# A two-layer graph and attention kernel: another order of work on TensorE and on VectorE

## The diff under test

On TensorE a pair is now: scores, transposes of the probabilities, context, output product, transposed reciprocals, jobs. The output product belongs to the step before. On VectorE the copy of the reciprocals, the second residual, the scaling of the context and the second layer norm's moments stand ahead of the pair's masks, and its variance between them; the first layer norm's `normalise1` stands behind both masks. The lags of these stages grow to fit. GpSimd's four `residual` slots are moved from 8, 10, 12, 14 to 8, 9, 10, 11. The order of the stores of the output among the other transfers is changed too.

```diff
-RINV_LAG, PV_LAG, CTX_LAG, WO_LAG, Y2_LAG, STATS2_LAG, NORM2_LAG = 7, 9, 9, 10, 11, 12, 15
+RINV_LAG, PV_LAG, CTX_LAG, WO_LAG, Y2_LAG, STATS2_LAG, NORM2_LAG = 7, 9, 11, 13, 15, 15, 17
-RESIDUAL_SLOTS, X_WITH_BIAS_SLOTS = (8, 10, 12, 14), (20, 21, 22, 24)
+RESIDUAL_SLOTS, X_WITH_BIAS_SLOTS = (8, 9, 10, 11), (20, 21, 22, 24)
 # transfers
                     stack_group(b - 1, 1, "q")
+                    store((b, -1), 0)
+                    load_mask(b - 1, NT - 1)
                     store((b, -1), 1)
-                    load_mask(b - 1, NT - 1)
-                    store((b, -1), 2)
                 load_adj(b)
                     copy_v(b - 1, 1)
+                    store((b, -1), 2)
                     store((b, -1), 3)
                 load_x(b)
-                store((b, 0), 0)
 # TensorE, context
-                if (n := due(graph, NT, max(step - NT, 0))) is not None:
+                if (n := due(graph, NT, max(step - NT - 1, 0) if step else -1)) is not None:
                     pe.wait_ge(y2_ready, n)
 # TensorE, a pair
                     scores(b, first)
                     scores(b, second)
-                    out_product(b, first)
-                    context(b, second)
                     turn(b, first)
                     turn(b, second)
+                    context(b, second)
+                    out_product(b, second)
                     turn_reciprocals(b, second)
 # VectorE, a pair
+                    copy_reciprocals(b, second)
+                    residual2(b, second)
+                    normalise_context(b, second)
+                    moments2(b, second)
+                    mask_scores(b, first)
+                    variance2(b, second)
+                    mask_scores(b, second)
                     if normalising:
                         normalise1(graph, 0)
-                    mask_scores(b, first)
-                    mask_scores(b, second)
-                    if normalising:
                         normalise1(graph, 1)
                     reciprocals(b, second)
                     widen_reciprocals(b, second)
                     copy_turned(b, first)
-                    moments2(b, first)
-                    variance2(b, first)
-                    copy_reciprocals(b, second)
-                    normalise_context(b, second)
-                    residual2(b, second)
                     normalise2(b, second)
 # GpSimd, a pair
-                    rstd_2(b, 2 * p)
+                    rstd_2(b, 2 * p + 1)
```

## The program it belongs to

```python
def gcn_layer(x, adj, W, b):
    return einsum('bnm,bmh->bnh', adj, einsum('bnf,fh->bnh', x, W)) + b

def gcn(x, adj, W1, b1, W2, b2, W3, b3):
    x = relu(gcn_layer(x, adj, W1, b1))
    x = relu(gcn_layer(x, adj, W2, b2))
    return gcn_layer(x, adj, W3, b3)

def attention(x, adj, Wq, bq, Wk, bk, Wv, bv, Wo, bo):      # 8 heads of 32
    q, k, v = (heads(einsum('bse,fe->bsf', x, W) + b) for W, b in ((Wq, bq), (Wk, bk), (Wv, bv)))
    scores = einsum('bhqd,bhkd->bhqk', q, k) * 32 ** -0.5
    attn = softmax(scores * (adj + adj)[:, None], axis=-1)
    ctx = einsum('bhqk,bhkd->bhqd', attn, v)
    return einsum('bse,fe->bsf', merge(ctx), Wo) + bo

x = layernorm(x + gcn(x, adj, ...))
x = layernorm(x + attention(x, adj, ...))
```

## Where the time went without the edit

| | |
|---|---|
| time, median of 3 runs | 1288.02 us (1287.06 to 1288.63) |
| the profiled execution: time, span | 1291.98 us, 1290.2 us |
| TensorE matmuls busy | 1196.6 us (93%) |
| VectorE busy | 938.0 us (73%) |
| ScalarE busy | 784.6 us (61%) |
| GpSimd busy | 331.5 us (26%) |
| mean granted TensorE clock | 0.977 |
| chain that ended last, by engine | PE 74%, DVE 10%, issue 5%, ACT 4%, POOL 3%, DMA 3% |

### Profiler output for the unedited kernel

How to read it: one execution, slowest core, us unless ns; L and a number is a source line. 1 busy time by engine, 2 the same in 40 slices (tenths; PEclk the granted TensorE clock), 3 DMA queues, 4 the chain that set the end, 5 groups by cost and what they waited for, 6 DMA issues and landing times.

```text
span 1290.2 us, 30353 instructions
## 1 busy us (share of the span) xinstructions
PE 1196.6 (93%) x10706; PEld 1014.4 (79%) x10706; DVE 938.0 (73%) x2607; ACT 784.6 (61%) x1764; POOL 331.5 (26%) x906
## 2 busy tenths in 40 slices
PE   6779999999999998999989999899999999899886
PEld 5667887888788787887878788787887878788764
DVE  3547777777777687777777777777778768777776
ACT  3146666656576566666666566666657656565675
POOL 3203223131322313123131321323132231322121
PEclk9889999989999999999999999999999999999999
DMA  5191855819367391945829276490936729174570
GB/s 175 21 154 56 139 100 77 166 28 148 77 113 134 51 152 53 143 96 86 157 39 148 66 126 121 64 168 27 151 86 107 140 45 153 59 119 71 76 122 18
DMA packets 91589, 130.02 MB, mean 101 GB/s; under 512 B 7336, under 2 KB 42288, under 8 KB 91440
## 3 DMA queue, kind: packets, MB, share of 16 engines
q1 hardware_dynamic: 91440, 128.09, 56.9%
HBM read 44.18 MB, written 8.39 MB: 41 GB/s over the span
## 4 chain that ended last, share of the span: by engine, by line
PE 74%; DVE 10%; issue 5%; ACT 4%; POOL 3%; DMA 3%; SPq 1%; DVEq 0%; ACTq 0%; POOLq 0%
PE job L381 38%; PE turn L504 15%; PE ctx_ps L528 9%; PE score L488 6%; PE ctx_ps L553 3%; DVE masked L707 3%; DVE hids_l L830 2%; ACT probs L605 2%; PE job L460 1%; ACT probsT L591 1%; DVE hids_h L828 1%; DMA q_stack<-q_l 1%; DMA mask<-in_adj 1%; ACT hid L620 1%; POOL rstd L976 1%
## 5 line engine op out<-in xcount | busy, mean ns | idle before, releaser
L605 ACT ACTIVATE probs<-masked,shift 128x512 f32<-128x512 f32 x512 | 368.0, 719 | 245.9 <-POOL shift L943 217.7
L707 DVE CUSTOM_DVE_ANT_0 masked<-score,mask 128x512 f32<-128x512 f32 x512 | 331.4, 685 | 30.3 <-PE score L488 30.1
L591 ACT ACTIVATE probsT<-turn 128x512 f32<-128x512 f32 x384 | 225.0, 586 | 157.8 <-PE turn L504 157.4
L943 POOL TENSOR_SCALAR shift<-rowmax 128x1 f32<-128x1 f32 x512 | 109.8, 216 | 789.4 <-DVE rowmax L707 788.1
L504 PE MATMUL turn<-ident,probs 128*128 128x128 f32 x2048 | 282.2, 281 | 3.3 <-ACT probsT L591 3.2
L504 PEld LDWEIGHTS turn<-ident,probs 128*128 128x128 f32 x2048 | 233.7, 143 | 46.8 <-issue 27.2
L488 PE MATMUL score<-k_stack,q_stack 128*128 128x512 f32 x512 | 174.6, 418 | 44.7 <-DVE rowmax L707 38.3
L528 PEld LDWEIGHTS ctx_ps<-probsT,v_use 128*32 128x32 f32 x4096 | 105.3, 110 | 63.5 <-ACT probsT L591 32.6
L528 PE MATMUL ctx_ps<-probsT,v_use 128*32 128x128 f32 x4096 | 139.4, 277 | 13.9 <-ACT probsT L591 10.4
L488 PEld LDWEIGHTS score<-k_stack,q_stack 128*128 128x128 f32 x512 | 91.0, 196 | 64.1 <-DVE rowmax L707 49.3
L849 DVE TENSOR_TENSOR prod_l<-job,prod_h 128x512 fp32r<-128x512 f32 x96 | 65.1, 688 | 50.5 <-ACT prod_h L630 48.7
(11 more groups left out here) (102 smaller groups left out, 2418.5 us busy)
## 6 DMA issues: line engine op xcount, KB each, us to landing
adj_in<-in_adj SPq DMA_DIRECT2D x16, 1024.0 KB, 6.0
mask<-in_adj SPq DMA_DIRECT2D x64, 256.0 KB, 10.3
k_stack<-k_h SPq DMA_DIRECT2D x64, 256.0 KB, 5.6
k_stack<-k_l SPq DMA_DIRECT2D x64, 256.0 KB, 8.3
q_stack<-q_h SPq DMA_DIRECT2D x64, 256.0 KB, 12.2
q_stack<-q_l SPq DMA_DIRECT2D x64, 256.0 KB, 12.7
x_in<-in_x SPq DMA_DIRECT2D x16, 512.0 KB, 9.2
v_use<-v_new SPq DMA_DIRECT2D x32, 256.0 KB, 5.4
```

The costliest lines, as they stand in the source:

```text
L591: act.activation(probsT[:, step % 2, h, :], turn_ps[k % 2][:], ACT.Copy).then_inc(copied_act, 1)
L605: act.activation(probs[:, k % 4, :], masked[:, k % MASKED, :], ACT.Exp, bias=shift[:, h:h + 1], scale=SCORE_SCALE, accum_out=rowsum[:, ste ...
L707: dve.tensor_tensor_reduce(masked[:, i % MASKED, :], score_ps[i % 2][:], mask[:, t, :], 1.0, float(np.finfo(np.float32).min), ALU.mult, AL ...
L943: pool.tensor_scalar(shift[:, h:h + 1], rowmax[:, h:h + 1], -SCORE_SCALE, None, ALU.mult).then_inc(shift_ready, 1)
```

## Expected

The prediction took TensorE to bound the kernel nearly everywhere. Its terms gave 1288 - 38 - 27 - 12 + 8 = 1219 us, said as 1222 us for the next waiting chain, with a range of 1203 to 1249.

## Timing with the edit

The edit hardly moved the run time (+0.39%).

| | before | after |
|---|---|---|
| time, median | 1288.63 us (9 runs, 1286.85 to 1290.23) | 1293.95 us (9 runs, 1291.34 to 1295.58) |
| ratio of the times | | 1.0039, 95% interval 1.0028 to 1.0049 |
| profiled execution: time, span | 1291.98, 1290.2 us | 1291.49, 1289.7 us |
| mean granted TensorE clock, profiled | 0.977 | 0.994 |

A forecast was written before the change was run, and what follows sets the result against it.

The forecast's parts named there:

- The scores' wait behind pair 8: At pair 8, once in each of 16 graphs: the scores' wait for the masks goes, all 38 us back.
- The low clock behind this wait: In the 5 us after each such wait: mean clock 0.66 goes, 1.7 us a graph, 27 us in all.
- TensorE's new order: On TensorE, transposes ahead of the context: its waits of 10.4 us for copies and 3.5 for y2 give 12 us back.
- Small work ahead of the masks: Around the light pair, up to five small VectorE instructions ahead of the masks cost 0.5 us a graph, 8 us.
- The strongest way to slower: Four odd pairs a graph: 1.4 us ahead of the masks shows in full, 90 us against 77, 1301 us; slower 0.03.

## Review

### Why the prediction was wrong

The main cause: the change holds a gain of 38 us and a loss of 43 us. With only `normalise1` behind the masks and the earlier residual slots (which of the two gives how much was not parted) the kernel took 1250.5 us against 1288.9 us before; the rest of the change then adds 43 us, to 1294. Some 30 of these come from one meeting: VectorE's copy of the transposed probabilities stands behind more work than before, and TensorE has nothing to do between its scores and the transposes that need the copy. In pair 14 of a graph (a pair is two of its 32 attention slots) the copy ends 1.51 us behind the start of the scores in place of 0.50, in pairs 2 and 4 0.73 us behind in place of 0.90 and 1.28 us ahead. TensorE's wait for that copy is 30.2 us. With the output product put back behind the scores it is 11.7 us and the kernel takes 1264.1 us; with VectorE's small work (the copied reciprocals, the second residual, the scaled context and its layer norm's moments and variance) put behind the masks instead, 13.2 us and 1261.4 us.

Step by step:

- **The scores' wait behind pair 8, the light pair without jobs of the next graph, goes, 38 us.** The wait went (38.3 to 4.0 us), for the reason given: masks no longer stand behind a wait for GpSimd. But not all of it was time. With this part alone the scores' wait fell by 36.4 us while the transposes' wait for ScalarE's copies rose by 18.1 us (3.2 to 21.3) and the context's by 3.2, which leaves 15 us. The new wait is 1.4 us a graph in the next pair, where GpSimd's `rstd` and `xs_l` hold up the shift.
- **The low clock behind this wait goes, 27 us.** It went, but 27 was too much, and the step that failed is that a low clock follows each wait and costs the same each time: one stretch of one graph, at 0.66, was multiplied by 16. In the second to fifteenth graphs the 5 us behind the wait were at 0.50 to 0.69 in nine and at 1.00 in five. Where the clock was full, the pair behind took 3.0 us, where it was low 3.8 to 4.5 us; the mean is 3.74 us. An estimate from the mean clock of the whole span is 0.981 against 0.993 (medians of the runs before, and of those with this part alone), 0.012 x 1270 = 15 us; from the two profiled executions, 0.977 and 0.992, it is 19 us. With the 15 us of waits that is 30 to 34 of the 38 us measured. The Trainium skill says in "TensorE: Matmul & The Clock Gate", in the part on the HAM clock gate, that the default state is throttled and that activity releases the throttle. The traces fit this: between 100 and 1200 us the mean clock is 0.98 with the 38.3 us of scores' waits and 1.00 without them.
- **TensorE's new order, a pair's transposes ahead of its context, gives 12 us.** This step failed. The waits that were to go did go: with the transposes ahead of the context alone the context waited 0.8 us in place of 13.9. But the kernel was 7.8 us slower, as the light pair's wait (42.5 us) and the low clock behind it (0.968 over the span) grew. Nor did the prediction ask what the transposes need: the same copies as the context. It took no account of the output product, which needs none of them and, put between the scores and the transposes of the changed kernel, gives 30 us.
- **Small work ahead of the masks costs 8 us.** This step failed too, and it is the term that turned the sign. The prediction asked only whether the next scores would wait for the masks, and was right there (4.0 us in all). It didn't follow what else stands behind the masks in VectorE's program: the reciprocals and the copy. The price, together with the output product's place, was about 30 us. Neither half has this price by itself: with the transposes straight behind the scores but the small work late, in the kernel before, the transposes waited 4.2 us in all.
- **The strongest way to slower** put the loss on masks in the four odd pairs with a second residual, and gave 1301 us. That the total was close to what came is luck: it set 90 us of loss against 77 of gain, and 43 and 38 were measured. Of the pairs that lose most, 2 and 4 do follow such pairs, and 14 follows pair 13, which has no second residual. The wait wasn't the scores' but the transposes'.

Of the 43 us the other 11 to 14 (1261.4 and 1264.1 against 1250.5) are still there when either half is put back, and their cause is open. With the output product first the trace shows 0.45 us in pairs 13 and 14, 0.33 in pair 6 and 0.16 in pair 10, some 15 us in all; with the masks first it shows 0.82 us in pairs 13 and 14 and nothing in pair 6. So only the loss in pairs 13 and 14 is common to both. The new lags, which moved the output product from pair 13 to 14, are an obvious candidate, but no run takes them back alone, nor the order of the stores. The part of GpSimd's residual slots, which were moved together with the masks, is open too; pair 6 puts it at some 5 us at most.

That costs don't add here was measured, too: with VectorE's small work behind the masks and TensorE's old order (output product, context, transposes) both put back the kernel took 1285.3 us, as the output product then waited 20.8 us for the scaled context, and the next context 11.2 us.

### What to carry to other kernels

When an instruction is put ahead of another in an in-order engine, follow everything behind it to its readers, not only the next one: here the next scores hardly waited for the masks (4.0 us in all), and the copy three instructions later was too late (30.2 us). When a pair's order on the bounding engine changes, look for the piece of work that needs nothing fresh, and keep it between the first instruction and the first one that waits. Time the parts of a combined change one by one, and the pairs of them, before you keep or drop it: this one held 38 us behind a result of +5, and two undoings worth 30 us each gave 3 us against the kernel before when made together.

### What the runs showed of the hardware

TensorE's busy share hid all of this: 93% before, 93% after, and 94% in the kernel that is 38 us faster.

```profile
PE 1193.5 (93%) x10706; PEld 1002.2 (78%) x10706; DVE 911.4 (71%) x2607; ACT 779.2 (60%) x1764; POOL 336.7 (26%) x906
```
```profile
PE 1172.6 (94%) x10706; PEld 1000.2 (80%) x10706; DVE 942.5 (75%) x2607; ACT 782.7 (63%) x1764; POOL 330.2 (26%) x906
```

The first is the changed kernel, the second the one in which only `normalise1` and the residual slots were moved. The Trainium skill warns in "Perfetto Trace Analysis", under Identifying the Most-Contended Engine, that matmul busy time is a poor measure of how close a kernel is to its roofline and points to the reached share of peak arithmetic and the share of weight loads. Here the latter does rise with the speed, from 78% to 80%, as the loads take the same 1002 and 1000 us of a shorter span; that kernel was also the one with 21 us less of matmul busy time.

Small waits went with hardly any loss of clock here: the changed kernel has 50 us of waits in front of its transposes, 2.2 us at the longest, and between 100 and 1200 us its mean clock is 1.00, while the kernel before, with one wait of about 2.5 us a graph, has 0.98. And the same wait was not always followed by the same clock. Two graphs of the kernel before, from the scores that had waited 2.47 and 2.48 us (length, busy time of PE, PEld, DVE, ACT and POOL, PE clock, DMA):

```profile
507.87:512.87 5.00, 4.38 (x52) 3.19 (x52) 4.34 (x14) 4.34 (x11) 2.49 (x6) 1.00 0.19 43
584.22:589.22 5.00, 4.81 (x20) 3.76 (x20) 4.34 (x14) 4.22 (x10) 2.48 (x6) 0.66 0.15 55
```

One stretch read in one graph is thus no price for all sixteen.
